# Causal mask of the wide diagonal row maxima: from matmuls on TensorE into the reduction on VectorE

## The chip, the core and the metric

The kernel runs on one core of one Trainium2 chip. A core has five engines that run side by side and wait for each other through semaphores: TensorE (PE in the profile; PEld is its weight load), VectorE (DVE), ScalarE (ACT), GpSimd (POOL) and SyncE (SP), which here only issues DMAs. The metric is the device time of one execution in microseconds (us), the median over several runs.

## The reference

The program is a small language model tower over 2048 tokens with width 192: an embedding, causal softmax attention with 12 heads of width 16, a soft mixture of experts, linear attention, and a mixture of experts with top-2 routing, each on a layer norm and with a residual. The change touches the first attention alone:

```
scores = einsum('bhid,bhjd->bhij', q, k) * norm      # 12 heads, 2048 x 2048
scores = where(causal, scores, -inf)
attn   = softmax(scores, axis=-1)
out    = einsum('bhij,bhjd->bhid', attn, v)
```

The softmax needs the maximum of each row over the keys that the causal mask leaves. The kernel computes these maxima in a pass of its own.

## The kernel before, in words

The first attention is `softmax_attention`. Its work is cut into 12 steps (`STEPS`): three groups `g` of four heads, and in each four chunks `c` of 512 queries; the last group takes its chunks from the widest to the narrowest. The four heads of a group are two pairs; the two heads of a pair lie on two halves of the 128 rows of TensorE, so that their two matmuls run side by side into two PSUM banks.

For each step there are four kinds of work, in one order for all engines:

- A *max unit* makes scores with queries on the 128 partitions: for a tile of 128 queries, one pair (or both), and a chunk of up to 512 keys, matmuls of line 782 write two PSUM banks, and VectorE takes the maximum of each row (line 856), one reduction per bank. In the diagonal chunk, the unit reaches as far as the tile's own keys, so it is 128, 256, 384 or 512 keys wide; its last 128 columns are half masked. Units of 128 and 256 keys hold both pairs; units of 384 and 512 keys, called wide here, hold one pair. There are 4 wide diagonal units in a step, 48 in all, with 96 reductions. The mask is added by four matmuls of line 758 (`add_mask`), with a constant matrix against an identity, into the same banks.
- A *turn* transposes the 16 negated maxima of each row (line 797); VectorE copies them to SBUF (line 874), and four small DMAs place them as two further rows below the queries. Thereby the later scores come out with the maximum taken off. Ahead of it stand three small dependent operations of VectorE (lines 864, 867, 869), the chain.
- A *score unit* makes scores the other way round, with keys on the partitions (line 816), again with masks (line 758) on the diagonal, and ScalarE takes the exponential (line 895).
- *Values* are the products of these with v (line 842).

Max units, turns and score units share seven PSUM banks. A unit may start when its banks have been read: by VectorE (semaphore `slot_read`) or ScalarE (`exped`). Each of the three engines works through its list strictly in order.

The order is written by a planner, `attention_order`. It keeps a clock for TensorE, VectorE and ScalarE with fixed prices in ns, asks at each step which of the four kinds could start first (with small handicaps), and takes that. The banks of a unit are chosen by it as well. In it a diagonal unit costs TensorE 290 (both pairs) or 200 (one pair) more. The max units stand in a fixed order among themselves and may run ahead of the scores by two steps; what the planner decides is how the four kinds interleave.

The masks come from `constants` as bf16, loaded in `embed`. Each stage of the program is a block of its own that all engines leave together, so the time of a stage adds to the whole.

Of the kernel before, what the change touches and what calls it, by code (L numbers as in the profile page):

```python
# [11 lines left out]
ALU = mybir.AluOpType  # L12
# [3 lines left out]
P = 128  # L16
# [5 lines left out]
QW = 512  # L22
# [35 lines left out]
MASKED = -1.0e30  # L58
# [14 lines left out]
def constants():  # L73

    p, f = np.arange(P)[:, None], np.arange(P)[None, :]
    c = np.zeros((P, C_ALL), np.float32)
    c[:, C_ID:C_ID + P] = p == f
    c[:, C_TRI:C_TRI + P] = p <= f
    c[:, C_ONE:C_ONE + P] = 1
    c[:, C_IOTA:C_IOTA + CAP] = np.arange(CAP)  # L80
    c[:, C_PIDX] = np.arange(P)
    c[:, C_SEL4:C_SEL4 + HG] = p == HROW * np.arange(HG)[None, :] + DK0
    c[:, C_RANK:C_RANK + E] = np.arange(E, 0, -1)
    c[:, C_TILE:C_TILE + NT] = np.arange(1, NT + 1)[None, :]
    c[:, C_SPARE] = S // 2 + np.arange(P)

    c[:, C_SHIFT] = [HSTACK <= row % DB < HSTACK + SHIFT_ROWS for row in range(P)]

    pos = np.arange(S, dtype=np.float32)[:, None]
    even = np.arange(0, D, 2, dtype=np.float32)  # L90
    exponent = -(even / np.float32(D)) * np.float32(math.log(10000.0))
    angle = pos * np.exp(exponent.astype(np.float64)).astype(np.float32)
    pe = np.stack([np.sin(angle), np.cos(angle)], axis=-1).reshape(S, D).astype(np.float32)


    halves = [np.float32(p == f), np.where(f > p, MASKED, 0), np.where(p > f, MASKED, 0)]
    masks = np.concatenate([np.tile(x[at * DB:(at + 1) * DB], (2, 1)) for x in halves for at in range(2)], axis=1)


    place = np.zeros((P, 4 * P), np.float32)  # L100
    row = np.arange(P)
    for m in range(2):
        for at, part in enumerate(PIECES[m]):
            place[row, (2 * m + part) * P + DB * (row % (2 * DK0) // DK0) + at * DK0 + row % DK0] = 1
    return c, pe, masks.astype(np.float32), place


class Core:
# [124 lines left out]
def embed(nc, k, a, att, loads):  # L233
# [18 lines left out]
    with nc.Block() as block:  # L252
        @block.sync
        def _(sp):
            sp.dma_start(tok, a["x"].to_broadcast([VOCAB, S])).then_inc(landed, 16)
            sp.dma_start(k.cst[:, :], a["consts"]).then_inc(landed, 16)

            sp.dma_start(masks, a["masks"]).then_inc(masks_landed, 16)
            sp.dma_start(place, a["place"].rearrange("p (t n) -> p t n", n=DB)).then_inc(place_landed, 16)

            sp.wait_ge(landed, 16 * 2)
            for x in loads:
                x.load(sp)

        @block.gpsimd
        def _(pool):
# [196 lines left out]
def attention_order():  # L463
# [25 lines left out]
    while vi < len(slot_of):  # L489
# [21 lines left out]
        if kind == "max":  # L511
# [2 lines left out]
            _, pairs, kc, width = unit  # L514
            diagonal = kc == STEPS[s][1]
            cols = width * len(pairs)
            pe = when + ISSUE * len(pairs) + diagonal * (290 if len(pairs) == 2 else 200)
            drain = when + LAT + cols / 2.4 + diagonal * (290 if len(pairs) == 2 else 200)
            for bank in at:
                dve = max(dve, drain + SEM) + 73 + cols / 0.96  # L520
                bank_free[bank], held_by[bank] = dve + 87 + SEM, "max"
# [175 lines left out]
def softmax_attention(nc, k, att):  # L697
# [7 lines left out]
    JT = HG * TPQ  # L705
    SCALE = DK0 ** -0.5
    pmax = k.sb("pmax", [P, 2, TPQ, HG, NQ])
    negm = k.sb("negm", [P, 2, HG, TPQ])
    mparts = k.sb("mparts", [P, 2, HG, SHIFT_ROWS, TPQ], F32R)
    mT = k.sb("mT", [SHIFT_ROWS * JT, 2, P], F32R)  # L710
# [24 lines left out]
    with nc.Block() as block:  # L735
# [12 lines left out]
        def _(te):  # L748
# [23 lines left out]
            for what, s, arg, banks in order:  # L772
                g, c = STEPS[s]
                if what == "max":
# [4 lines left out]
                    for at, pair in enumerate(pairs):  # L779
                        for i in range(2):  # L780
                            rows = slice(DB * i, DB * i + HSTACK)
                            mm = nc.tensor.matmul(k.PS[:, banks[i], at * width:(at + 1) * width], qs[rows, 2 * g + pair, qt * P:(qt + 1) * P],  # L782
                                                  ks[rows, 2 * g + pair, kc * QW:kc * QW + width], start=at == 0, stop=not diagonal,
                                                  skip_group_check=diagonal)
                    if diagonal and len(pairs) == 2:
                        mm = add_mask(banks, lambda ps: ps[:, 0:2 * width].rearrange("p (a n) -> p a n", a=2)[:, :, width - P:width], 1)
                    elif diagonal:
                        mm = add_mask(banks, lambda ps: ps[:, width - P:width], 1)
                    mm.then_inc(slot_made, 1)
                    for bank in banks:  # L790
                        n_reads += 1
# [54 lines left out]

        @block.vector
        def _(dve):
            for i, (what, s, arg, banks) in enumerate(slot_order):
                dve.wait_ge(slot_made, i + 1)  # L850
                if what == "max":
                    qt, pairs, kc, width = arg
                    row = pmax[:, s % 2, qt % TPQ]
                    for half, bank in enumerate(banks):
                        heads = slice(half, HG, 2) if len(pairs) == 2 else slice(2 * pairs[0] + half, 2 * pairs[0] + half + 1)
                        nc.vector.tensor_reduce(row[:, heads, kc], k.PS[:, bank, 0:width * len(pairs)].rearrange("p (a n) -> p a n", n=width),  # L856
                                                AX.X, ALU.max).then_inc(slot_read, 1)
                    if reads[i + 1] == reads_to_max[s]:
# [1172 lines left out]
def program(nc, a, out):  # L2031
    with ExitStack() as ctx:
        k = Core(nc, ctx)
        w_router = Weights(nc, k, "w_router", a["L1_ffn_w_router"])
        with k.room():
            slots = Slots(nc, k, a)
            mlp = mlp_weights(k, a)
            with k.room():
                att = {
                    "wo": k.sb("wo0", [P, 2, D]),  # L2040
                    "masks": k.sb("masks", [P, 3, 2, P], BF16),
                    "v": k.sb("v0", [P, NT, VROW]),
                    "qs": k.sb("qs", [P, NPAIRS, S]),
                    "ks": k.sb("ks", [P, NPAIRS, S]),
                }
                att["wo_loads"] = Loads(k.nc, k.sem("wo0_landed"), [
                    (att["wo"][:, 0, :], a["wo0"][0:P, :]), (att["wo"][DB:P, 1, :], a["wo0"][P:D, :])])
                with k.room():
                    k.rows(0)
                    att["place"] = k.sb("head_place", [P, 4, P], F32R)  # L2050
                    att["parts"] = k.sb("qk_parts", [P, RING, 2, QW], F32R)
                    w = [Weights(nc, k, f"w0_{m}", a[f"w{m}0"]) for m in "qkv"]
                    with k.room():
                        embed(nc, k, a, att, loads=w)
                    layernorm(nc, k, splits=w)
                    softmax_project(nc, k, w, att)
                with k.room():
                    att["o"] = k.sb("o0", [P, NG, S])
                    with k.room():
                        softmax_attention(nc, k, att)  # L2060
                    with k.room():
                        softmax_out(nc, k, att, loads=[slots, mlp["loads"]])
# [58 lines left out]
def laid_out(inputs):  # L2121

    arrays = {}
    for name, x in inputs.items():
        x = np.asarray(x)
        arrays[_HOST.get(name, name)] = np.ascontiguousarray(x.T) if name in _HOST else np.ascontiguousarray(x)
    arrays["L0_ffn_scale"] = arrays["L0_ffn_scale"].reshape(1, 1)
    arrays["consts"], arrays["pe"], arrays["masks"], arrays["place"] = constants()
    return arrays


# [13 lines left out]
```

## Time and profile before

| | |
|---|---|
| median of 3 runs | 846.03 us (845.88 to 847.41) |
| profiled execution, its own time | 845.97 us |
| its span in the profile | 843.9 us |
| PE busy | 718.5 us, 85% of the span |
| DVE busy | 564.2 us, 67% |
| ACT busy | 448.6 us, 53% |
| POOL busy | 115.5 us, 14% |
| first attention | 87.7 to about 415 us of the span |

The span is the profiled execution without 2.1 us around it. Busy shares are averages over stages of different kinds; for a change in one stage the rows of that stage count. A row of a wait tells the engine, the line that waited, the engine and line that released it, the time in total and how often. PE waits show mostly on PEld, since the weight load goes first.

### The profile page before, as it was taken

The numbers are of one execution on the slowest core, as the hardware profiler recorded it, in microseconds if no ns is written. First come the engines' busy times: TensorE is split into PE (matmuls) and PEld (weight loads), VectorE is DVE, ScalarE is ACT, GpSimd is POOL, SyncE is SP. The second block draws the span as 40 slices with busy tenths as digits, with TensorE's granted clock in tenths as the row PEclk, the third lists the DMA queues.
The fourth block names the chain that finished last, engine by engine and source line by source line (L and its number), as shares of the span: only waits on it lengthen the run. The fifth ranks groups of instructions, "written<-read, shape, count | busy, mean of one in ns | idle before, by whom it ended". The sixth has DMA issues, their size and how long they took to land. (4 is left out here: it accounts for less than half of the span.)

```text
span 843.9 us, 13985 instructions
## 1 busy us (share of the span) xinstructions
PE 718.5 (85%) x5199; PEld 496.7 (59%) x5199; DVE 564.2 (67%) x1269; ACT 448.6 (53%) x941; POOL 115.5 (14%) x91
## 2 busy tenths in 40 slices
PE   5598688889999999999966878999862999999992
PEld 4475443343443434342563767989732899999992
DVE  5746898897999989880186195046657765666651
ACT  0455244556777767779735237822252654556540
POOL 0300000000000000000004010000034015555553
PEclk9899569797999999999998769999975989999997
DMA  6000000000000000000110000000031035456534
GB/s 175 1 1 0 9 2 1 1 3 2 2 2 2 2 1 3 2 2 2 17 23 25 2 1 10 1 2 2 1 95 46 1 106 100 95 107 123 97 37 99
DMA packets 28989, 25.33 MB, mean 30 GB/s; under 512 B 7312, under 2 KB 26646, under 8 KB 28822
## 3 DMA queue, kind: packets, MB, share of 16 engines
q1 hardware_dynamic: 19660, 18.10, 7.7%
q0 software_dynamic: 6912, 4.72, 5.3%
q10 hardware_dynamic: 2352, 1.63, 0.7%
q8 instruction: 43, 0.70, 0.3%
q14 instruction: 22, 0.18, 0.1%
HBM read 17.95 MB, written 7.86 MB: 31 GB/s over the span
## 5 line engine op out<-in xcount | busy, mean ns | idle before, releaser
L856 DVE TENSOR_REDUCE pmax<-PS 128x1 f32<-128x512 f32 (+3 forms) x432 | 252.4, 652 | 30.4 <-PE PS L782 19.2
L895 ACT ACTIVATE probs<-PS 128x512 f32<-128x512 f32 x408 | 212.3, 612 | 97.9 <-PE PS L816 66.2
L782 PE MATMUL PS<-ks,qs 48*128 48x512 f32 (+2 forms) x480 | 107.2, 477 | 11.9 <-DVE pmax L856 7.2
L842 PE MATMUL PS<-probs,v 128*32 128x512 f32 (+1 forms) x960 | 115.2, 562 | 1.5 <-ACT o L898 1.4
L816 PE MATMUL PS<-qs,ks 50*128 50x512 f32 (+1 forms) x480 | 96.3, 439 | 10.0 <-DMA qs<-mT 5.3
L782 PEld LDWEIGHTS PS<-ks,qs 48*128 48x128 f32 x480 | 48.4, 206 | 94.0 <-DVE pmax L856 51.6
L1799 POOL DMA_INDIRECT row_sums<-expert_out,slot_index x48 | 78.2, 1630 | 114.4 <-DVE expert_out L1885 81.0
L341 POOL TENSOR_SCALAR xn<-h,mv,rstd 128x192 f32<-128x192 f32 x8 | 9.4, 1184 | 514.6 <-DVE rstd L370 403.3
L816 PEld LDWEIGHTS PS<-qs,ks 50*128 50x128 f32 x480 | 47.8, 199 | 48.4 <-ACT probs L895 18.3
L1837 PE MATMUL PS<-wo_parts,hid_high 128*128 128x384 f32 x240 | 70.2, 362 | 6.0 <-issue 4.9
L1838 PE MATMUL PS<-wo_parts,hid_low 128*128 128x192 f32 x240 | 60.1, 251 | 0.0
L1892 DVE SCALAR_TENSOR_TENSOR hid_low<-PS,hid_high 128x320 fp32r<-128x320 f32 x96 | 45.1, 488 | 22.4 <-ACT hid_high L1991 21.9
L221 PE MATMUL PS<-xin_high,wi_high 128*128 128x320 f32 x192 | 60.0, 319 | 0.0
L221 PE MATMUL PS<-xin_high,wi_low 128*128 128x320 f32 x192 | 59.1, 316 | 0.0
L758 PE MATMUL PS<-masks 64*128 64x128 bf16 (+1 forms) x528 | 49.9, 265 | 0.0
L1837 PEld LDWEIGHTS PS<-wo_parts,hid_high 128*128 128x128 f32 x240 | 45.0, 188 | 8.0 <-issue 6.6
L2001 ACT ACTIVATE expert_out<-PS,slot_gates 128x192 f32<-128x192 f32 x40 | 16.8, 421 | 60.0 <-PE PS L1838 60.0
L1991 ACT ACTIVATE hid_high<-PS 128x320 fp32r<-128x320 f32 x96 | 39.9, 439 | 14.4 <-PE PS L221 13.4
L1838 PEld LDWEIGHTS PS<-wo_parts,hid_low 128*128 128x128 f32 x240 | 45.8, 191 | 0.0
L415 PE MATMUL PS<-cst,xn 128*128 128x128 f32 x64 | 23.1, 373 | 22.7 <-ACT xn L399 21.9
L1885 DVE SCALAR_TENSOR_TENSOR expert_out<-PS,slot_gates,expert_out 128x192 f32<-128x192 f32 x40 | 16.7, 417 | 33.0 <-ACT expert_out L2001 32.7
L842 PEld LDWEIGHTS PS<-probs,v 128*32 128x32 f32 x960 | 20.0, 109 | 31.8 <-issue 17.7
(265 smaller groups left out, 1285.6 us busy)
## 6 DMA issues: line engine op xcount, KB each, us to landing
wo<-in_L_ffn_wo SPq DMA_DIRECT2D x8, 576.0 KB, 4.6
wi<-in_L_ffn_wi SPq DMA_DIRECT2D x8, 384.0 KB, 3.5
wi<-in_L_ffn_wi SPq DMA_DIRECT2D x16, 192.0 KB, 4.2
xn<-in_pe ACTq DMA_DIRECT2D x4, 384.0 KB, 6.1
row_sums<-h SPq DMA_DIRECT2D x2, 768.0 KB, 9.3
out<-row_sums SPq DMA_DIRECT2D x2, 768.0 KB, 5.7
qs<-mT SPq DMA_DIRECT2D x48, 4.0 KB
row_sums<-expert_out,slot_index POOLq DMA_INDIRECT x48, 3.5
```

Source lines behind the costliest of these rows:

```text
L221: last = nc.tensor.matmul(out, w, x, start=i == 0, stop=i == len(pairs) - 1)
L758: mm = nc.tensor.matmul(out, att["masks"][rows, 0, half, :], moving, start=False, stop=half == 1, skip_group_check=True)
L782: mm = nc.tensor.matmul(k.PS[:, banks[i], at * width:(at + 1) * width], qs[rows, 2 * g + pair, qt * P:(qt + 1) * P], ks[rows, 2 * g + pair ...
L816: mm = nc.tensor.matmul(k.PS[:, banks[i], at:at + n], ks[rows, 2 * g + pair, kt * P:(kt + 1) * P], qs[rows, 2 * g + pair, c * QW + start:c ...
L842: mm = nc.tensor.matmul(k.PS[HROW * j:HROW * (j + 1), B_PV, start:start + cols], v[:, kt, row:row + HROW], probs[n % PROBS][:, j, at:at + ...
L856: nc.vector.tensor_reduce(row[:, heads, kc], k.PS[:, bank, 0:width * len(pairs)].rearrange("p (a n) -> p a n", n=width), AX.X, ALU.max).th ...
L895: nc.scalar.activation(dst, src, ACT.Exp, scale=SCALE).then_inc(exped, 1)
L1799: nc.gpsimd.indirect_dma_start(moe["sums"][half], bass.IndirectOffsetOnAxis(index[:, e, at:at + 1], 0), eo[:, e % 2, s, :], None, compute_ ...
L1837: mm(out, hh[:, t, rows], wop[:, e % 2, t].rearrange("p k d -> p (k d)"), start=t == 0, stop=False, skip_group_check=True)
L1838: last = mm(out[:, 0:D], hl[:, t, rows], wop[:, e % 2, t, 0, :], start=False, stop=t == NF - 1, skip_group_check=True)
L1892: nc.vector.scalar_tensor_tensor(hl[:, t, s * SH:(s + 1) * SH], k.PS[:, n % RING, 0:SH], 0.0, f(hh[:, t, s * SH:(s + 1) * SH]), ALU.max, A ...
L1991: nc.scalar.activation(hh[:, t, s * SH:(s + 1) * SH], k.PS[:, n % RING, 0:SH], ACT.Relu).then_inc(hid_high, 1)
```

## The change

VectorE adds the mask while it takes the maximum, in the wide diagonal units alone. A new constant `reach` (128 x 512 float32, zero but for its last 128 columns) is made on the host and loaded by one more DMA of 256 KB on SyncE's queue in `embed`. For the 96 reductions, `tensor_tensor_reduce` adds the slice of `reach` to the bank, writes the sum back to the same bank, and leaves the row maximum in `pmax`. The four mask matmuls of such a unit go. The narrow diagonal units, and all masks of the score units, stay as they were. The planner no longer charges TensorE for the mask of a wide unit, and charges VectorE as before; its order comes out different.

```diff
+    reach = np.zeros((P, QW), np.float32)
+    reach[:, QW - P:] = np.where(f > p, MASKED, 0)
...
+            sp.dma_start(att["reach"][:, :], a["reach"]).then_inc(att["reach_landed"], 16)
...
-            pe = when + ISSUE * len(pairs) + diagonal * (290 if len(pairs) == 2 else 200)
-            drain = when + LAT + cols / 2.4 + diagonal * (290 if len(pairs) == 2 else 200)
+            masking = 290 if diagonal and len(pairs) == 2 else 0
+            pe = when + ISSUE * len(pairs) + masking
+            drain = when + LAT + cols / 2.4 + masking
...
                     if diagonal and len(pairs) == 2:
                         mm = add_mask(banks, lambda ps: ps[:, 0:2 * width].rearrange("p (a n) -> p a n", a=2)[:, :, width - P:width], 1)
-                    elif diagonal:
-                        mm = add_mask(banks, lambda ps: ps[:, width - P:width], 1)
...
+            dve.wait_ge(att["reach_landed"], 16)
             for i, (what, s, arg, banks) in enumerate(slot_order):
...
+                        if kc == STEPS[s][1] and len(pairs) == 1:
+                            nc.vector.tensor_tensor_reduce(k.PS[:, bank, 0:width], k.PS[:, bank, 0:width], reach[:, QW - width:QW], 1.0, 2 * MASKED,
+                                                           ALU.add, ALU.max, accum_out=row[:, heads, kc]).then_inc(slot_read, 1)
+                            continue
```

VectorE's list at the first step, where all units are diagonal; before, with the reductions of the narrow units (128x2) and of the wide ones (128x1), then the chain:

```order
L856 TENSOR_REDUCE pmax<-PS 128x2 x4
L856 TENSOR_REDUCE pmax<-PS 128x1 x8
L864 TENSOR_REDUCE negm<-pmax 128x4x4
L867 CAST mparts<-negm 128x4x4
L869 TENSOR_TENSOR mparts<-negm,mparts 128x4x4
```

And now, from the same place on:

```order
L864 TENSOR_REDUCE pmax<-PS 128x2 x4
L861 ISA PS,pmax<-PS,reach 128x384
L861 ISA pmax 128x1
L861 ISA PS,pmax<-PS,reach 128x384
L861 ISA pmax 128x1
```

Each of the eight wide reductions has become two instructions: one over the 384 or 512 columns, which writes PSUM too, and one that writes a single column to `pmax`.

TensorE's list in the second half of step 1's max units (782), with scores (816), masks (758) and values (842) of step 0 in between; before:

```order
L782 MATMUL PS<-ks,qs 128x384 x2
L758 MATMUL PS<-masks 128x128 x4
L816 MATMUL PS<-qs,ks 128x128 x2
L816 MATMUL PS<-qs,ks 128x384 x2
L758 MATMUL PS<-masks 128x256 x4
L782 MATMUL PS<-ks,qs 128x512 x2
L816 MATMUL PS<-qs,ks 128x256 x4
L758 MATMUL PS<-masks 128x2x128 x4
L782 MATMUL PS<-ks,qs 128x512 x2
L842 MATMUL PS<-probs,v 32x512 x4
L782 MATMUL PS<-ks,qs 128x512 x2
L758 MATMUL PS<-masks 128x128 x4
```

And now (787 is the max unit, 819 the score, 763 the mask, 845 the values):

```order
L787 MATMUL PS<-ks,qs 128x384 x2
L845 MATMUL PS<-probs,v 32x512 x4
L787 MATMUL PS<-ks,qs 128x512 x2
L819 MATMUL PS<-qs,ks 128x128 x2
L819 MATMUL PS<-qs,ks 128x384 x2
L763 MATMUL PS<-masks 128x256 x4
L787 MATMUL PS<-ks,qs 128x512 x2
L819 MATMUL PS<-qs,ks 128x256 x4
L763 MATMUL PS<-masks 128x2x128 x4
L787 MATMUL PS<-ks,qs 128x512 x2
L845 MATMUL PS<-probs,v 32x128 x4
L845 MATMUL PS<-probs,v 32x384 x4
```

The mask behind the wide max unit is gone, and values of step 0 stand earlier among the max units of step 1. Shifts of this kind, by one to three units, go through all steps.

## Rows read from the trace of the kernel before

**Rows 1.** Windows of the first attention: us, busy and count by engine, PEclk, DMA share, GB/s
```profile
87.70:212.00 124.30, 107.78 (x779) 50.50 (x783) 108.69 (x203) 58.60 (x111) 0.00 (x0) 0.77 0.01 3
212.00:378.30 166.30, 159.57 (x1350) 67.35 (x1342) 150.59 (x276) 124.13 (x240) 0.00 (x0) 0.99 0.01 2
378.30:415.00 36.70, 34.95 (x335) 12.34 (x335) 0.62 (x3) 35.34 (x71) 0.00 (x0) 1.00 0.01 2
```

**Rows 2.** Waits, 87.7 to 378.3 us: who waited for whom, us, times, longest
```profile
PEld PS L782 <- DVE pmax L856: 51.6, 73, 1.7
PEld PS L782 <- ACT probs L895: 24.2, 32, 0.8
DVE pmax L856 <- PE PS L782: 19.2, 31, 2.0
...
DVE pmax L856 <- PE PS L758: 10.4, 16, 2.9
...
PEld PS L842 <- ACT probs L895: 8.9, 31, 0.6
PEld PS L816 <- DVE pmax L856: 7.8, 22, 0.7
...
PEld PS L797 <- ACT probs L895: 5.8, 7, 1.1
...
PEld PS L816 <- ACT probs L895: 5.3, 13, 1.1
```

**Rows 3.** Waits, 378.3 to 416 us
```profile
PEld PS L816 <- ACT probs L895: 13.0, 17, 0.8
```

**Rows 4.** Groups by shape, whole run: busy, mean ns of one, idle before
```profile
L856 DVE TENSOR_REDUCE pmax<-PS 128x1 f32<-128x512 f32 x336 | 207.9, 681 | 21.2 <-PE PS L782 19.2 <-PE PS L758 1.4
...
L856 DVE TENSOR_REDUCE pmax<-PS 128x1 f32<-128x384 f32 x48 | 23.8, 549 | 3.4 <-PE PS L758 3.4
...
L666 DVE TENSOR_TENSOR qk_parts<-PS,qk_parts 128x512 fp32r<-128x512 f32 x16 | 11.0, 689 | 23.6 <-ACT qk_parts L686 20.6 <-PE PS L636 2.6
```

**Rows 5.** Timeline 249 to 256 us: start, length, engine, line, operation, idle before
```profile
252.70 3.68 DVE L856 TENSOR_REDUCE pmax<-PS 128x1 f32<-128x512 f32 x6 [0.59 <-PE PS L782]
...
254.50 0.39 PE L816 MATMUL PS<-qs,ks 50*128 50x512 f32 x2
...
254.73 0.29 PE L758 MATMUL PS<-masks 64*128 64x128 bf16 x4
...
254.83 0.53 PE L816 MATMUL PS<-qs,ks 50*128 50x128 f32 x4
```

**Rows 6.** Timeline 372 to 384 us
```profile
373.71 0.48 PE L782 MATMUL PS<-ks,qs 48*128 48x512 f32 x2
...
374.03 0.29 PE L758 MATMUL PS<-masks 64*128 64x128 bf16 x4
...
374.13 1.02 PE L816 MATMUL PS<-qs,ks 50*128 50x512 f32 x4
...
378.08 0.18 DVE L864 TENSOR_REDUCE negm<-pmax 128x16 f32<-128x16 f32 x1
```

**Rows 7.** Timeline 87 to 100 us
```profile
94.66 0.18 DVE L864 TENSOR_REDUCE negm<-pmax 128x16 f32<-128x16 f32 x1
94.88 0.17 DVE L867 CAST mparts<-negm 128x16 fp32r<-128x16 f32 x1
95.09 0.17 DVE L869 TENSOR_TENSOR mparts<-negm,mparts 128x16 fp32r<-128x16 f32 x1
95.18 2.48 DVE L856 TENSOR_REDUCE pmax<-PS 128x1 f32<-128x512 f32 x4
```

**Rows 8.** Timeline 0 to 12 us, SyncE's queue
```profile
9.66 1.73 SPq L200 DMA_DIRECT2D w_v<-in_wv  x3
```

**Rows 9.** The page's DMA issues: KB each, median us to landing
```profile
xn<-in_pe ACTq DMA_DIRECT2D x4, 384.0 KB, 6.1
```

More of the change, by code:

```diff
@@ L104, in constants @@
             place[row, (2 * m + part) * P + DB * (row % (2 * DK0) // DK0) + at * DK0 + row % DK0] = 1
-    return c, pe, masks.astype(np.float32), place
+    return c, pe, masks.astype(np.float32), place, reach
 class Core:
@@ L707, in softmax_attention @@
     pmax = k.sb("pmax", [P, 2, TPQ, HG, NQ])
+    reach = att["reach"]
     negm = k.sb("negm", [P, 2, HG, TPQ])
@@ L782, in _ @@
                             mm = nc.tensor.matmul(k.PS[:, banks[i], at * width:(at + 1) * width], qs[rows, 2 * g + pair, qt * P:(qt + 1) * P],
-                                                  ks[rows, 2 * g + pair, kc * QW:kc * QW + width], start=at == 0, stop=not diagonal,
-                                                  skip_group_check=diagonal)
+                                                  ks[rows, 2 * g + pair, kc * QW:kc * QW + width], start=at == 0, stop=not diagonal or len(pairs) == 1,
+                                                  skip_group_check=diagonal and len(pairs) == 2)
                     if diagonal and len(pairs) == 2:
                         mm = add_mask(banks, lambda ps: ps[:, 0:2 * width].rearrange("p (a n) -> p a n", a=2)[:, :, width - P:width], 1)
-                    elif diagonal:
-                        mm = add_mask(banks, lambda ps: ps[:, width - P:width], 1)
                     mm.then_inc(slot_made, 1)
@@ L2041, in program @@
                     "masks": k.sb("masks", [P, 3, 2, P], BF16),
+                    "reach": k.sb("reach", [P, QW]),
                     "v": k.sb("v0", [P, NT, VROW]),
@@ L2047, in program @@
                     (att["wo"][:, 0, :], a["wo0"][0:P, :]), (att["wo"][DB:P, 1, :], a["wo0"][P:D, :])])
+                att["reach_landed"] = k.sem("reach_landed")
                 with k.room():
@@ L2127, in laid_out @@
     arrays["L0_ffn_scale"] = arrays["L0_ffn_scale"].reshape(1, 1)
-    arrays["consts"], arrays["pe"], arrays["masks"], arrays["place"] = constants()
+    arrays["consts"], arrays["pe"], arrays["masks"], arrays["place"], arrays["reach"] = constants()
     return arrays
```

## The prediction

> **What bounds the kernel now.** I read the windows of the first attention first, since the change touches this stage alone and every engine leaves it together. They show three stretches [rows 1]. From 87.7 to 212 us TensorE is busy 107.8 of 124.3 us and VectorE 108.7, at a mean granted clock of 0.77, so part of it runs at 1.2 GHz. From 212 to 378.3 us TensorE is busy 159.6 of 166.3 us (96%) at 0.99, and VectorE 150.6 (91%). After 378.3 us VectorE is done and TensorE and ScalarE share the rest, ScalarE with 35.3 of 36.7 us. So the reader must not take the 96% at its word: the length of a matmul contains its pipeline, and two engines are near full at once.
>
> The waits tell which of the two sets the pace, and they are read second [rows 2]. In the first two stretches TensorE's weight loads wait 51.6 + 7.8 = 59.4 us for a bank that VectorE's maximum frees. For ScalarE they wait 24.2 + 8.9 + 5.8 + 5.3 = 44.2 us. VectorE waits for TensorE 19.2 + 10.4 = 29.6 us. Of these three, 133.2 us in all, VectorE is what is waited for in 45%, ScalarE in 33% and TensorE in 22%. I use these shares as weights: a microsecond that is added on VectorE shows in the time with about 0.45, one saved on TensorE with about 0.22. That is a choice, not a measurement; its ends are 0 and 1 for each. For the first weight there is a check: VectorE has 290.6 us in the two stretches and idles for TensorE in 29.6 us of them, one tenth, so it has little room to hide additions in, and the true weight can well be higher. After 378.3 us nothing of VectorE counts, TensorE waits for ScalarE there [rows 3], and no wide max unit is left; that tail of 37 us keeps its length.
>
> **What goes on TensorE.** 48 wide units lose four mask matmuls each. In the timeline a score unit of two 512-column matmuls starts at 254.50, its masks at 254.73 and the next unit at 254.83 [rows 5]: the masks take 0.10 us. At a wide max unit the starts are 373.71, 374.03 and 374.13 [rows 6]: 0.42 us in all, where the matmuls alone took 0.23 in the row before, so the masks cost 0.19 with the gap ahead of them. Ends: 0.10 and 0.19; I take 0.18, since the second is the shape that goes. 48 x 0.18 = 8.6 us (ends 4.8 and 9.1). The unit's bank is also ready for VectorE this much earlier, but that matters only where VectorE idles: the reductions that waited for masks on units of 384 columns idled 3.4 us and on single 512 units 1.4 us [rows 4], 4.8 us at most.
>
> **What comes on VectorE.** 96 reductions, 48 of 384 columns and 48 of 512, become an operation with two inputs and a second instruction that writes the maximum. The first part: a reduction over 512 columns takes 681 ns, a two-input operation from PSUM and SBUF over 512 columns 689 ns [rows 4]. I take 0.01 us for it; writing PSUM in place is in no row, and is a rival below. The second part is in no row either. What bounds it are the small operations of the chain [rows 7]: the last of them, which nothing behind it waits for, starts at 95.09 and the next reduction at 95.18, 0.09 us; those that wait for their forerunner start 0.22 and 0.21 us apart. The long reductions agree with a small fixed part: six in 3.68 us [rows 5] are (3.68 - 0.68) / 5 = 0.60 us from start to start, and between 384 and 512 columns a reduction grows by 132 ns [rows 4], 1.03 ns a column, so 0.60 - 0.53 = 0.07 us is left beside the columns. The read of the maximum needs what the operation ahead of it left, but in the engine itself, without a semaphore. Nearest is the row of 0.09; I take 0.12 for a part of the dependence. Ends 0.07 and 0.22. Together 96 x (0.01 + 0.12) = 12.5 us (ends 96 x 0.07 = 6.7 and 96 x 0.23 = 22.1).
>
> [...]
>
> **What moves.** The order changes by a few units in all steps: the planner sees TensorE 0.2 us cheaper at a wide unit and does not charge VectorE's second instruction. So it offers VectorE max units a little faster than VectorE can take them. Behind a max unit that waits for its bank, scores and values wait in TensorE's list as well, and ScalarE behind them. I put nothing on this by itself; it is a reason to keep the first weight. The load of `reach` stands behind the loads of w_v, issued by about 11.4 us [rows 8]; four loads of 384 KB took 6.1 us each to land [rows 9], and VectorE needs `reach` at 87.7 us. It costs nothing, with some 70 us of cover; without the cover it would be of the order of those 6 us. VectorE's one added wait has all its reductions behind it, but ends at once.
>
> **The sum.** The profiled execution has 843.9 us of span and 2.1 us around it, 845.97 us, which stands 0.06 below the median of the runs. 12.5 x 0.45 = +5.6 us for VectorE, 8.6 x 0.22 = -1.9 us for TensorE: +3.7 us. 846.0 + 3.7 = 849.7; I say 850.
>
> **Rivals.**
>
> *TensorE sets the pace; faster.* For it: 96% busy from 212 us on [rows 1], and VectorE's 29.6 us of idle time [rows 2] could swallow all of the 12.5 us. Then the 8.6 us of masks come off in full: 837, or about 841 if half of it comes through. Against it: the 59.4 us of bank waits on VectorE, twice what VectorE waits. It decides only if the second instruction weighs next to nothing: with my weights the break-even is at 1.9 / (0.45 x 96) = 0.044 us for the two parts together, below every row.
>
> [...]
>
> *The second instruction waits for the first to drain.* Its price is the 0.21 us of the dependent chain [rows 7] and VectorE, now without idle time, sets the pace: 96 x 0.22 = 21.1 us at a weight of 0.6 is 12.7, less 1.9: 857. Each of these instructions would also hold its bank longer, which is what TensorE already waits for.
>
> *In-place PSUM traffic slows the columns.* No row of VectorE reads and writes PSUM at once. If reading and writing the same bank took turns, each column would cost 1.03 ns more: 48 x 0.40 + 48 x 0.53 = 44.6 us, at a weight of 0.9 for an engine that then sets the pace: +40, 886. Nothing in the profile speaks for it but that no row excludes it.
>
> A word on the clock: with the masks gone TensorE does less in the first stretch, where the granted clock is already 0.77 [rows 1], and could be granted 2.4 GHz later. But while VectorE sets the pace, a slower TensorE costs less than its own time. I keep this inside the range.
>
> **How the numbers follow.** Changes within 0.2% (1.7 us) are what a measurement of this kernel can't tell from none. The forecast, 848 to 854, has 0.44; the drain case, 854 to 862, 0.19; the PSUM case 0.05; cancelling 0.18; faster 0.14. So slower 0.68, same 0.18, faster 0.14. For 8 in 10 the range leaves out the PSUM case and the better part of the faster one: 845 to 861.
>
> **What would show each step.** The page of the changed kernel should show 192 fewer mask matmuls (336 in place of 528), 96 operations over 384 or 512 columns at about 560 and 690 ns, and 96 small ones; the starts of two such operations in a row should be 0.72 us apart at 512 columns and not 0.60. VectorE's waits for TensorE should fall from 29.6 us towards 20, and TensorE's waits for VectorE's maxima rise above 59.4. VectorE's last maximum, now at 378.1 us [rows 6], should end near 382, and the tail behind it stay at 37 us. I am wrong if VectorE's maxima end earlier than 378 us (TensorE set the pace), if the long operation takes well over 700 ns (PSUM), or if the tail changes its length (the order then matters by itself).

## The result and the profile after

The changed kernel took 861.69 us in the median of four runs (858.15 to 862.53), the kernel before 846.15; the ratio is 1.0139, with a 95% interval of 1.0093 to 1.0184 (an estimate from the single times, not the quotient of the medians). Measured again (12 runs, beside 29 of before) it took 858.07 us, ratio 1.0085 (1.0048 to 1.0122). By these ratios it is slower both times, by 7 to 12 us. The forecast was 850 and slower.

The profiled execution took 858.15 us and has a span of 855.2 us, 11.3 us more than before. The windows say where they are: attention up to VectorE's last maximum, attention behind it, all later stages, and, among these, the linear attention, whose code is the same. Columns as in [rows 1]:

```profile
87.10:377.90 290.80, 263.14 (x1901) 112.98 (x1901) 263.86 (x572) 179.77 (x343) 0.00 (x0) 0.87 0.01 2
377.90:419.00 41.10, 37.88 (x369) 13.47 (x367) 0.81 (x4) 39.29 (x79) 0.00 (x0) 1.00 0.01 2
419.00:855.20 436.20, 362.83 (x2419) 326.63 (x2419) 251.62 (x673) 196.50 (x458) 107.27 (x75) 0.88 0.23 48
...
442.00:459.50 17.50, 9.48 (x38) 6.30 (x39) 13.53 (x44) 7.74 (x21) 4.67 (x5) 0.60 0.20 58
556.80:618.60 61.80, 57.60 (x464) 52.36 (x464) 37.76 (x144) 14.59 (x47) 0.00 (x0) 0.94 0.01 1
```

The same stretches of the kernel before, cut at the same instructions:

```profile
87.70:378.10 290.40, 267.21 (x2125) 117.85 (x2125) 259.11 (x477) 182.53 (x350) 0.00 (x0) 0.89 0.01 2
378.10:415.70 37.60, 35.12 (x337) 12.34 (x335) 0.79 (x4) 36.13 (x73) 0.00 (x0) 1.00 0.01 2
415.70:843.90 428.20, 354.09 (x2419) 320.02 (x2419) 251.59 (x673) 196.25 (x458) 106.96 (x75) 0.90 0.24 49
438.60:456.10 17.50, 8.71 (x38) 5.72 (x39) 13.55 (x45) 7.67 (x21) 4.61 (x5) 0.74 0.21 57
552.50:611.10 58.60, 54.42 (x464) 49.33 (x464) 37.65 (x144) 14.53 (x47) 0.00 (x0) 1.00 0.01 2
```

The attention grew from 328.0 to 331.9 us, by 3.9 us where 3.7 were forecast. But the growth is not where it was forecast: VectorE's last maximum ends at the same time (378.1, 377.9), and the tail behind it went from 37.6 to 41.1 us, with 79 operations on ScalarE in place of 73. And 8.0 us lie in stages that nothing touched, where TensorE's granted clock fell. Read in windows of 1 us, it stood at half clock there (0.50) for 106 us in place of 86: the linear attention ran at full clock before (1.00) and at 0.94 after, 3.2 us longer with the same 464 matmuls. The layer norm (from 438.6 us before, from 442.0 after) already shows it, 0.60 against 0.74, at the same length. What the two clocks mean for a matmul stands in the timeline of the kernel before: of 512 columns (line 221), they start at 39.16, 39.59 and 40.02 us at 0.50, and at 50.04, 50.27 and 50.50 us at 1.00. So one takes 0.43 us at half clock, 1.2 columns a ns, which the prediction and the expectations write as 1.2 GHz, and 0.23 us at full.

VectorE's new operation in the trace of the changed kernel, first by shape, then in the timeline of the first step (columns as in [rows 4] and [rows 5]):

```profile
L861 DVE CUSTOM_DVE_ANT_0 PS<-PS,reach 128x512 f32<-128x512 f32 x48 | 31.9, 722 | 1.9 <-PE PS L787 1.8
...
L861 DVE CUSTOM_DVE_ANT_0 PS<-PS,reach 128x384 f32<-128x384 f32 x48 | 25.3, 587 | 1.6 <-PE PS L787 1.6
...
L861 DVE DVE_READ_ACCUMULATOR2_ANT pmax<- 128x1 f32 x96 | 13.5, 140 | 0.0
```

```profile
92.99 0.14 DVE L861 DVE_READ_ACCUMULATOR2_ANT pmax<- 128x1 f32 x1
92.99 0.73 DVE L861 CUSTOM_DVE_ANT_0 PS<-PS,reach 128x512 f32<-128x512 f32 x1
...
93.64 0.14 DVE L861 DVE_READ_ACCUMULATOR2_ANT pmax<- 128x1 f32 x1
93.64 0.73 DVE L861 CUSTOM_DVE_ANT_0 PS<-PS,reach 128x512 f32<-128x512 f32 x1
94.29 0.14 DVE L861 DVE_READ_ACCUMULATOR2_ANT pmax<- 128x1 f32 x1
94.29 0.73 DVE L861 CUSTOM_DVE_ANT_0 PS<-PS,reach 128x512 f32<-128x512 f32 x1
```

The read of one maximum starts in the same moment as the next long operation, and the starts are 0.65 us apart, 0.05 more than for the plain maximum. The busy time of the read, 13.5 us, is no cost by itself. From 384 to 512 columns the operation grows by 135 ns, 1.05 ns a column against 1.03 for the plain maximum [rows 4]: writing PSUM in place adds no more than 0.02 ns to a column.

The waits of the first 290 us:

```profile
PEld PS L787 <- DVE pmax L864: 46.6, 66, 1.7
...
DVE pmax L864 <- PE PS L787: 16.8, 28, 1.4
...
PEld PS L787 <- DVE pmax L861: 12.7, 17, 1.7
...
PEld PS L819 <- DVE pmax L864: 8.9, 20, 0.9
...
DVE pmax L864 <- PE PS L763: 4.9, 6, 1.5
...
PEld PS L819 <- DVE pmax L861: 3.6, 7, 0.8
...
DVE PS L861 <- PE PS L787: 3.4, 8, 1.2
```

TensorE's waits for VectorE's banks rose from 59.4 us [rows 2] to 46.6 + 12.7 + 8.9 + 3.6 = 71.8 us, and VectorE's waits for TensorE fell from 29.6 to 16.8 + 4.9 + 3.4 = 25.1 us. Both went the way that was forecast, the second by half as far.

### The profile page after: what moved, and what is told of

Its sections match the earlier page's. It is cut to its first block and busy times, and to the rows that moved or that the text cites. A ratio compares the mean times of both kernels' runs of the same rounds, so it can differ in the third digit from the quotient of the medians.

```text
span 855.2 us, 13699 instructions
## 1 busy us (share of the span) xinstructions
PE 724.8 (85%) x5007; PEld 498.8 (58%) x5007; DVE 569.0 (67%) x1365; ACT 449.2 (53%) x941; POOL 115.9 (14%) x91
## 5 line engine op out<-in xcount | busy, mean ns | idle before, releaser
L864 DVE TENSOR_REDUCE pmax<-PS 128x1 f32<-128x512 f32 (+2 forms) x336 | 200.6, 662 | 22.6 <-PE PS L787 16.8
L787 PE MATMUL PS<-ks,qs 48*128 48x512 f32 (+2 forms) x480 | 109.0, 487 | 12.8 <-DVE pmax L864 6.6
L787 PEld LDWEIGHTS PS<-ks,qs 48*128 48x128 f32 x480 | 49.6, 212 | 99.4 <-DVE pmax L864 46.6
L223 PE MATMUL PS<-xin_high,wi_high 128*128 128x320 f32 x192 | 59.4, 316 | 0.0
L861 DVE CUSTOM_DVE_ANT_0 PS<-PS,reach 128x384 f32<-128x384 f32 (+1 forms) x96 | 56.9, 654 | 3.5 <-PE PS L787 3.4
```

Source lines behind the costliest of these rows:

```text
L223: last = nc.tensor.matmul(out, w, x, start=i == 0, stop=i == len(pairs) - 1)
L861: nc.vector.tensor_tensor_reduce(k.PS[:, bank, 0:width], k.PS[:, bank, 0:width], reach[:, QW - width:QW], 1.0, 2 * MASKED, ALU.add, ALU.ma ...
```

## The experiments

In the single times of these kernels there are groups, 7 to 8 us apart. Beside the experiments the kernel before was run 82 times: 50 runs at 844.8 to 848.7 us, 32 at 852.9 to 854.9, nothing between. So each row below gives both groups, beside one profile's attention (to the end of its last copy on ScalarE) and the rest of the span. A median over such groups says how often each came up, and no difference of 2 us should be read from it. Profiles of one and the same attention differ as well: its first stretch, up to VectorE's last maximum, took 289.9 to 292.3 us in the five profiles of kernels whose attention does the work of before. A difference of about 2 us between two profiles is within that.

| kernel | attention | rest | single times, us (runs) |
|---|---|---|---|
| before | 328.0 | 428.2 | 844.8 to 848.7 (50), 852.9 to 854.9 (32) |
| constant alone | 327.9 | 429.0 | 845.5 to 847.6 (8), 853.8 (2) |
| new order alone | 327.7 | 428.9 | 844.8 to 846.5 (9), 854.1 (1) |
| new operation, masks kept, old order | 332.7 | 436.4 | 848.0 to 849.5 (5), 855.1 to 858.6 (4), 863.2 (1) |
| new operation, masks gone, old order | 334.9 | 436.4 | 856.4 to 861.9 (4) |
| masks gone, plain maximum, new order | 329.4 | 432.5 | 848.0 to 851.8 (6), 857.1 to 860.4 (6) |
| changed, masks' work added again | 336.1 | 434.8 | 852.7 (1), 860.1 to 861.8 (5) |
| changed | 331.9, 331.9 | 436.2, 437.0 | 854.1 to 863.0 (16) |

**The constant alone.** `reach` is made, loaded and waited for; masks, maxima and order are those of before.

```diff
+            sp.dma_start(att["reach"][:, :], a["reach"]).then_inc(att["reach_landed"], 16)
+            dve.wait_ge(att["reach_landed"], 16)
```

> The kernel before with the new constant alone: reach is loaded and VectorE waits for it at the head of the attention, masks, maxima and order stay as before. Theory A (in the changed kernel the attention itself grew by about 3.5 us, and the other 7.8 us are time that unchanged later stages lost to a lower granted clock, for which the constant is no cause): within 2 us of before, 844 to 848, attention 88.4 to 416.6 us as before. Rival B (the load, its semaphore or its 2 KB of SBUF per partition slow the rest): 852 to 856, with the later stages 5 to 8 us longer.

846.28 us, ratio 0.9986 (0.9946 to 1.0026). The load costs nothing, and leaves the later stages alone. Rival B falls.

**The new operation alone.**

```diff
 # changed kernel, with the planner's old prices and
+                    elif diagonal:
+                        mm = add_mask(banks, lambda ps: ps[:, width - P:width], 1)
```

> The masks stay on TensorE in the wide units and VectorE adds them once more (the doubled mask leaves the result the same); order as before. So this is the cost of the VectorE operation by itself: 96 times 0.65 instead of 0.60 us and 0.51 instead of 0.465 us, 96 x 0.05 = 4.6 us on VectorE. Theory A: the attention grows by 2 to 5 us and the later stages only by what their granted clock says. Rival C (the custom VectorE operation leaves something behind that slows later stages): later stages 5 to 8 us longer although the clock in them is as before, total 855 to 859.

852.29 us, ratio 1.0043 (0.9997 to 1.0089; the ratio leaves out the run at 863.2). The windows up to the last maximum and behind it:

```profile
87.50:382.70 295.20, 270.17 (x2125) 118.99 (x2125) 264.14 (x573) 182.89 (x350) 0.00 (x0) 0.89 0.01 2
382.70:420.20 37.50, 34.98 (x335) 12.32 (x335) 0.77 (x4) 36.00 (x72) 0.00 (x0) 1.00 0.01 2
```

The first stretch grew from 290.4 to 295.2 us at the same granted clock, 4.8 us. What was added on VectorE is about 4.6 us: 48 x 0.05 at 512 columns, and 48 x 0.045 at 384, where the starts are 0.51 us apart against 0.465. By this profile a microsecond on VectorE counts in full, where my weight was 0.45. The single times say less: the middle run of the lower group is at 848.2, some 2 us above that of before (846), and that of the upper group some 4 us above. So the weight lies between about 0.45 and 1, and these runs do not fix it. The tail is as before. Rival C falls too, by the single times: five runs ended at 848.0 to 849.5, at a mean granted clock of 0.905 to 0.909 like the short runs of before, with the custom operation in place.

**The masks gone in the old order.**

```diff
-            masking = 290 if diagonal and len(pairs) == 2 else 0
+            pe = when + ISSUE * len(pairs) + diagonal * (290 if len(pairs) == 2 else 200)
```

> The changed kernel with the planner's old prices, so the order of before: masks gone from TensorE and VectorE's new operation, nothing else moved. Against the run with both masks it shows what TensorE's 192 matmuls are worth in place. Theory A: attention 1 to 3 us longer than before, 1 to 2 us shorter than in the changed kernel; the total also by the clock. Rival D (the moved order is what costs): attention as before or shorter, at 327 us or less, and the total at 846.

858.34 us, ratio 1.0112 (1.0035 to 1.019). Rival D falls: with the old order it is not faster. Theory A's numbers missed as well: the attention took 334.9 us, 6.9 us more than before and 3.0 us more than in the changed kernel, where 1 to 3 more and 1 to 2 less were expected.

```profile
86.80:384.30 297.50, 268.71 (x1933) 113.63 (x1933) 263.85 (x573) 183.19 (x350) 0.00 (x0) 0.87 0.01 2
384.30:421.70 37.40, 34.98 (x335) 12.33 (x335) 0.79 (x4) 35.94 (x72) 0.00 (x0) 1.00 0.01 2
```

Against the kernel with both masks, the 192 matmuls are gone and the first stretch is 2.3 us longer, at a granted clock of 0.87 in place of 0.89. TensorE's saving brought nothing here, and none of the four runs is as short as the five at 848.0 to 849.5 with both masks.

**The new order alone.**

> The kernel before with the planner's new prices alone, so very nearly the order of the changed kernel, masks on TensorE and plain maxima. Theory A: attention within 1.5 us of before; total within 2 us of before unless the granted clock of the later stages falls. Rival D (the order costs): attention 3 us longer, as in the changed kernel.

845.9 us, ratio 0.9974 (0.9936 to 1.0012); the edit is the planner's part of the diff.

```profile
87.10:373.40 286.30, 261.50 (x2093) 115.14 (x2093) 259.01 (x477) 179.03 (x342) 0.00 (x0) 0.90 0.01 2
373.40:414.80 41.40, 38.17 (x369) 13.55 (x369) 0.77 (x4) 39.90 (x80) 0.00 (x0) 1.00 0.01 2
```

This is the reading I had left out. The new order lets VectorE run ahead: its last maximum comes 4.7 us earlier, of which 0.6 us are the earlier start of the attention; the first stretch is 4.1 us shorter. What stands aside for it are scores, and they are done later: 80 operations of ScalarE behind the last maximum against 73, and ScalarE, the engine that is full there (39.9 of 41.4 us), needs about 0.5 us for each. The tail is 3.8 us longer and the sum the same, 327.7 against 328.0 us. In the changed kernel this gain hides the growth of the first stretch (286.3 us here, 290.8 there), and the longer tail is what shows.

**The masks gone, plain maximum.**

```diff
-                        if kc == STEPS[s][1] and len(pairs) == 1:
-                            nc.vector.tensor_tensor_reduce(...)
-                            continue
```

> The changed kernel with a plain maximum on VectorE: the wide diagonal units are masked nowhere (their maxima run over masked columns too, so a row may be shifted by a larger value than its own maximum), order as in the changed kernel. This is the saving on TensorE alone. My step put 48 x 0.18 = 8.6 us at a weight of 0.22, 1.9 us. Theory G (the granted clock falls in the attention when the mask matmuls go, 74 us at 1.2 GHz against 61 to 65 with them): attention 327 to 330 us, no gain or a loss. Rival H (the masks' time counts once VectorE's addition is away): attention 322 to 326, total 3 to 5 us below before, run for run at equal clock of the later stages.

854.44 us, ratio 1.0063 (1.0019 to 1.0106): TensorE has 192 matmuls less, VectorE nothing more, and the kernel is slower. Against the new order alone (286.3 us, clock 0.90), the first stretch is longer:

```profile
86.90:375.10 288.20, 262.64 (x1901) 112.56 (x1901) 259.00 (x477) 179.48 (x343) 0.00 (x0) 0.87 0.01 2
```

Both groups of single times stand some 5 us above those of the new order alone. Rival H falls. Theory G (the clock falls with the masks) fits, and all the profiles together say more than this one. Read in windows of 1 us, the first stretch stands at half clock for 55 to 65 us in the seven profiles of kernels that have the wide masks on TensorE, and for 68 to 75 us in the six without them. Between two kernels that differ in the masks' matmuls alone or nearly so, it is 58 against 75 us here, and 65 against 75 us in the old order. As an estimate from these rows, 10 to 17 us at half the clock cost TensorE up to 5 to 8.5 us, about what the masks' matmuls would have saved it (8.6 us by my forecast).

**The masks' work without the masks.** Four matmuls of the same shape ahead of each wide unit:

```diff
+                    if diagonal and len(pairs) == 1:
+                        for half in range(2):
+                            for i in range(2):
+                                rows = slice(DB * i, DB * (i + 1))
+                                nc.tensor.matmul(k.PS[:, banks[i], width - P:width], att["masks"][rows, 0, half, :], att["masks"][rows, 1, half, :],
+                                                 start=half == 0, stop=half == 1)
```

> The changed kernel with four matmuls of the masks' shape put ahead of the matmuls of each wide diagonal unit, in the same bank, and overwritten by them: TensorE has the work of before again, VectorE's operation stays. Theory G (the mask matmuls kept the granted clock up; without them 74 us of the attention run at 1.2 GHz against 61): 58 to 66 us at 1.2 GHz in the attention, and single times down to 848 to 850 as with both masks, 5 us below the changed kernel's lowest, although TensorE has about 9 us more to do. Rival J (the masks' time was saved in full, the clock fell for another reason): attention 2 to 5 us longer than the changed kernel's 331.7.

860.12 us, ratio 1.0109 (1.0055 to 1.0163). Theory G, as it was put (the amount of work holds the clock up), fails its test:

```profile
87.20:382.20 295.00, 269.33 (x2093) 118.30 (x2093) 263.73 (x572) 179.29 (x343) 0.00 (x0) 0.86 0.01 2
```

The clock did not recover: 0.86, and 82 us at half clock. The first stretch is 4.2 us longer than in the changed kernel, half of what I had put on the matmuls. So the clock goes with the masks, but not because of the amount of TensorE's work alone; what it hangs on stays open. This and the two runs above do not agree on what TensorE's masks are worth: taken out behind the unit they brought a loss of 2 us twice, put in ahead of it they cost 4 us. Each is one profile, and profiles of the same attention differ: the whole of it took 327.5 to 329.9 us in five profiles of that of before (the kernels with something added behind it among them), 329.0 to 331.9 us in four of the changed one. What holds is that no run shows a gain from the saving.

### The later stages

The changed kernel again, unedited:

> The changed kernel once more, unedited, on the chip of the next three, for how its single times spread. In the profiles so far the unchanged stages behind the attention come at two lengths: about 427 us in the kernel before and with the constant alone, about 435 to 436 in the changed kernel and two others, with the granted clock lower in the linear attention and the experts. The kernel before shows two levels too, 845 to 848 and 853 to 854 us, 8 us apart. Theory E (which of the two the later stages take hangs on the moment at which the attention ends, against when the chip re-decides the clock; the change reaches them only through that): most runs at 858 to 862, some near 850. Rival F (something in the changed attention makes the later stages slow every time): no run below 857.

858.07 us. No run came near 850, as theory E had it, but there are five at 854 to 856.5, where rival F had none below 857. So neither is decided, and the following moved the later stages without touching the attention.

**Pauses.** TensorE waits at the head of the output projection for memsets on VectorE:

```diff
+            te.wait_ge(idled, 3)
+            for i in range(3):
+                if i:
+                    dve.wait_ge(idled, i)
+                nc.vector.memset(idle[:, :], 0.0).then_inc(idled, 1)
```

> The changed kernel with a pause of about 2 us of TensorE between the attention and its output projection (three memsets on VectorE that TensorE waits for). Theory E: the later stages start at another moment against the clock's decisions and more of the runs take the short length; those runs end near 852 (850 + 2), below the changed kernel's 861 although work was added; the profile then shows the stages behind the pause at 427 to 429 us. Rival F: the pause adds its 2 us everywhere, 860 to 864.

> The kernel before with a pause of about 1.4 us in the same place. Theory E: more of its runs fall to the long later stages, 855 to 856, where 8 of 25 do without the pause. Rival F: 847 to 848, the median moved by the 1.4 us and the share of long runs as before.

> The kernel before with the same pause as before, of five memsets in place of two, about 3.3 us. With two (1.3 us) no run was below 852.6, though the attention was not longer: the later stages took 436.8 us in place of 427.4. Theory E (the later stages' clock hangs on the moment at which they start, and not on how much is added): the longer pause can pass the bad moment, so part of the runs end at 848.5 to 851.5, below all with the shorter pause, and the later stages without the pause return to 427 to 429 us. Rival I (a pause of TensorE as such pulls the clock down, the longer the more): no run below 854.5.

| kernel | attention | rest | single times, us (runs) |
|---|---|---|---|
| changed, pause of 2 us | 329.0 | 438.1 | 855.9 to 856.7 (3), 863.8 to 864.7 (3) |
| before, pause of 1.3 us | 327.5 | 437.2 | 852.6 to 856.0 (6), 859.8 to 863.4 (6) |
| before, filling of 1.3 us (below) | 328.0 | 437.0 | 854.0 to 857.0 (3), 862.5 to 863.3 (3) |
| before, pause of 3.3 us | 329.9 | 438.9 | 857.4 to 857.9 (4), 865.1 to 865.6 (2) |

A pause of 1.3 us put the kernel before on 857.93 us, ratio 1.0115 (1.0074 to 1.0156): none of its 12 runs is in the lower group moved by the pause, 846 to 850. Its layer norm and linear attention read like those of the changed kernel:

```profile
439.30:456.80 17.50, 9.24 (x38) 6.21 (x39) 13.56 (x45) 7.75 (x21) 4.60 (x5) 0.60 0.23 57
554.00:615.80 61.80, 57.57 (x464) 52.27 (x464) 37.74 (x145) 14.63 (x47) 0.00 (x0) 0.94 0.01 1
```

So a delay of that size, with no new operation and no mask moved, is enough to lose about 7.5 us behind it. Two expectations of theory E missed. In the changed kernel the pause of 2 us gave no run near 852 and no short later stages; its lower runs, 855.9 to 856.7 us, are below rival F's 860 too. In the kernel before, the pause of 3.3 us did not bring the time back: no run is below 857.4 us, as rival I had it. That left it open whether the moment or TensorE's idling counts.

The table shows a third level as well. Half of the delayed runs (14 of 30 with the filling of 1.3 us) stand 7 to 8 us higher again, at 860 to 866 us, at a mean granted clock of 0.878 to 0.886, where the other delayed runs have 0.891 to 0.904 and the short runs of before 0.904 to 0.912. Every profile of a delayed kernel is of its lower group, so where the higher runs lose their time no trace shows.

**Fillings.** In place of the pause, matmuls of no use on TensorE: 2.5 us in the changed kernel, and 1.3 us in the kernel before.

```diff
+            for _ in range(3):
+                nc.tensor.matmul(k.PS[:, 7, 0:448], k.ident, o[:, 0, 0:448], start=True, stop=True)
```

> The changed kernel with about 2.2 us of matmuls of no use on TensorE (three of 448 columns in float32) at the head of the output projection, so that the later stages start later without TensorE having idled. Theory E: the moment shifts as with the pause of 2 us; if it meets the good one, runs at 851 to 854 appear, below the 854.1 that is the lowest of 16 runs of the changed kernel. Rival F (the changed attention makes the later stages slow whatever their start): 856 to 865.

> The kernel before with about 1.3 us of matmuls of no use on TensorE (three of 256 columns in float32) at the head of the output projection, where the pause of 1.3 us stood: the same shift in time, but TensorE works in it. The pauses put all 18 runs of the kernel before on the long later stages; the filling of 2.5 us put 6 or 7 of 12 runs of the changed kernel on the short ones. Theory E (the moment decides): as with the pause, few or no runs below 852. Theory K (TensorE's activity ahead of the layer norm decides: idle time there lowers the clock behind it, work holds it up): most runs at 846 to 849.5, as many short ones as without the filling or more.

The changed kernel got faster by added work: 851.36 us in the median, ratio to before 1.0026 (0.9988 to 1.0064), seven of twelve runs at 847.6 to 852.5 and five at 853.7 to 857.3, where the changed kernel had none of 16 below 854.1. The two were run on different chips, but the kernel before had 9 short runs of 17 beside the one and 16 of 29 beside the other. Rows of this kernel, attention first, then the later stages, the layer norm and the linear attention:

```profile
87.80:376.00 288.20, 260.02 (x1901) 111.16 (x1901) 263.45 (x572) 179.74 (x343) 0.00 (x0) 0.88 0.01 2
376.00:417.20 41.20, 37.93 (x369) 13.46 (x367) 0.82 (x5) 39.38 (x79) 0.00 (x0) 1.00 0.01 2
417.20:848.10 430.90, 356.25 (x2425) 321.24 (x2425) 251.55 (x673) 196.37 (x457) 106.95 (x75) 0.90 0.23 48
442.40:459.90 17.50, 8.61 (x38) 5.65 (x39) 13.55 (x45) 7.62 (x21) 4.61 (x5) 0.73 0.20 58
556.10:614.80 58.70, 54.43 (x465) 49.33 (x464) 37.67 (x145) 14.63 (x47) 0.00 (x0) 1.00 0.01 2
```

Without the 2.5 us of the filling the rest is 428.4 us, that of before. The tail of the attention is still 41.2 us: this part of the change is there, the loss behind it is gone. The filling on the kernel before did the opposite: 859.74 us, ratio 1.0136 (1.0085 to 1.0187), no run of six below 853.96, the layer norm at 0.60 and the linear attention at 0.94:

```profile
440.00:457.50 17.50, 9.45 (x38) 6.30 (x39) 13.53 (x44) 7.73 (x21) 4.67 (x5) 0.60 0.20 56
554.70:616.60 61.90, 57.61 (x465) 52.37 (x464) 37.80 (x145) 14.61 (x47) 0.00 (x0) 0.94 0.01 1
```

TensorE worked there in the 1.3 us in which it idled in the pause, with the same outcome. Theory K falls for the kernel before.

Two traces side by side show how so short a delay can act. In the profiles of the kernel before and of its filled version the clock falls and rises at the same moments all through the attention (first from 88.6 to 109.1 us, in both). Behind it both clocks fall at 440.2 us. The layer norm's operation of line 352 started at 438.6 us in the one and at 440.0 us in the other. The stretches from 440.2 us on, the kernel before first:

```profile
440.20:447.00 6.80, 3.52 (x16) 2.98 (x16) 6.51 (x27) 2.82 (x8) 2.39 (x2) 0.50 0.44 116
447.00:450.40 3.40, 2.90 (x18) 1.69 (x17) 3.30 (x8) 3.22 (x10) 0.00 (x0) 1.00 0.01 3
```

```profile
440.20:447.00 6.80, 2.17 (x9) 1.77 (x10) 5.72 (x25) 2.61 (x10) 2.39 (x2) 0.50 0.50 138
447.00:450.40 3.40, 3.37 (x16) 2.65 (x15) 3.33 (x10) 2.64 (x7) 0.00 (x0) 0.50 0.05 14
```

The kernel before had 3.52 us of TensorE's work behind it when its clock rose at 447.0 us. The filled one had 2.17 us at that moment, and its clock rose only at 450.4 us. The same reading of all 14 profiles orders them without an exception, by the time from that operation of the layer norm (line 352, or 355 where `reach` is in the kernel) to the next fall of the clock:

| next fall of the clock | kernels | later stages less the added work, us |
|---|---|---|
| 1.2 to 1.7 us behind it | before, constant alone, new order alone, changed with filling | 428.2 to 429.0 |
| 2.6 and 2.7 us behind it | plain maximum, masks' work added again | 432.5, 434.8 |
| 0.2 us ahead of it to 0.8 us behind it | the other eight, the changed kernel twice | 435.6 to 437.0 |

The two kernels of the middle row have the layer norm at 0.77, no lower than before (0.74), and the linear attention at 0.94. The changed kernel with the pause of 2 us stands at 0.5 us and the one with the filling at 1.4 us, so their difference fits the moment as well and need not be one of idling against work. In its two profiles the changed kernel stands at 0.2 and 0.4 us: there its attention ended at an unlucky moment. So the moment at which the later stages start, against the falls of the clock and to within a microsecond, goes with what they take, and both kernels can be put on either side of it by work of no use. For the 14 runs of the changed kernel without a trace it is inferred from this.

The first fall of the clock in the attention lies at 88.6 us in the kernel before, at 87.2 us in the changed one, and over the 14 profiles between 86.1 and 88.8, and the single times of one unchanged kernel fall into two groups. If the falls came at moments that have nothing to do with the kernel, a constant delay would not change how often each group comes up, which it does here (none of 24 delayed runs of the kernel before is short, against 50 of 82 without delay); why the runs favour one side, no run shows.

No version beat the kernel before. The new order alone equals it within the noise.

## Why the prediction was right, and where it was wrong

*The sign and the size.* Slower was right. 850 was too low: by the ratio the changed kernel stands at 857.9 us and inside the range, by the median of its first four runs 0.7 us above its upper end. That it lies inside is luck in part. It lies in the band of 854 to 862 that I gave to the drain case, which the runs exclude, and two thirds of the loss come from stages that my sum did not hold. That 0.2% is all that a measurement can't tell from none was too narrow too: one unchanged kernel ends 7 to 8 us apart.

*The scope of the sum, the step that failed.* I took all stages but the attention as fixed. They gave 8.0 of the profile's 11.3 us, by the clock (106 us at half clock in place of 86). I had looked for the clock in the attention alone and kept it "inside the range".

*VectorE's price.* 0.13 us for each of 96 was forecast, 12.5 us; 0.05 us is measured, below the lower end of my bound (0.07), which makes 4.6 us. I priced the read as an instruction behind another; its row begins with that of the next long operation.

*The weight of VectorE.* 0.45 forecast. One profile gives 4.8 us for 4.6 us, so near 1; the single times give 2 to 4 us. The first stretch of the changed kernel, over its four profiles, is 1.6 to 4.5 us longer than with the new order alone. So the weight stays open between 0.45 and 1. If it is near 1, as VectorE's one tenth of idle time had suggested, two errors cancel: a price over twice too high and a weight of half make 5.6 us where 4.8 were found. That the sum of the attention came near is then luck.

*TensorE's credit.* 1.9 us forecast, none found. I had put nothing on the clock in the attention. The changed kernel stood at half clock for 68 to 75 us of the first stretch in its four profiles, the kernel before, with the constant, a pause or the filling, for 55 to 65.

*The order.* Taken at nothing. In sum that is right, 327.7 against 328.0 us, but it is a gain of 4.1 us in the first stretch and a loss of 3.8 in the tail. Thus two signs that I named came out wrong, the last maximum at 382 us (377.9) and a tail of 37 us (41.1), while the attention's total came out as forecast in two profiles (3.9 us against 3.7) and at 1.0 and 1.4 us in two others. Of what was to show me wrong, the tail did change its length; the maxima ended at 377.9 us, but 290.8 us behind the start of the attention against 290.4 before, which is no gain.

*Rivals.* The PSUM case is excluded by the 1.05 ns a column (722 ns at 512 columns, where 690 were expected, is 0.03 us more), the drain case by the common starts (0.65 us apart, not 0.72 or more). Against TensorE as the pace setter stands the run with the masks gone and a plain maximum, which was slower. Gain and cost did not cancel (0.18) either: no run shows the gain. The load of `reach` cost nothing, as forecast.

## What to carry to other kernels

Before an operation is moved from one engine to another, ask what a microsecond on each of them is worth in this stage, and measure it with an edit that changes that engine alone; shares of waits left it open here. Ask also what the work that goes was doing for the clock: here 192 matmuls less brought TensorE more time at half clock (68 to 75 us against 55 to 65) and no gain. A new order of the work is judged at the end of the stage: what ran earlier here pushed 3.8 us into the tail, and the count of ScalarE's operations behind the last maximum, 80 against 73, showed it. When a profile's loss lies in code that nobody touched, read the granted clock there, run the kernel often enough to see groups in its single times, and shift the stage by a microsecond or two of work of no use before giving the loss to the change.

## What the runs showed of the hardware

- `tensor_tensor_reduce` with its maximum was two instructions on VectorE, 96 long ones and 96 reads, but the read (140 ns in its row) starts with the next long operation; the pair costs 0.65 us from start to start over 512 columns, against 0.60 for a plain maximum.
- VectorE read and wrote the same PSUM bank at 1.05 ns a column (587 ns at 384, 722 at 512), against 1.03 for a reduction that only reads it (549 and 681).
- 1.3 us of delay ahead of the later stages of the kernel before cost about 7.5 us in them, beside itself, with TensorE idle or busy in it; 2.5 us of useless matmuls lowered the median of the changed kernel by 6.7 us (on another chip).
- With the same falls of the clock up to there, 1.4 us of later start of the layer norm left the clock at 0.50 for 10.2 us in place of 6.8.
- Without the wide masks' matmuls the first stretch of the attention stood at half clock (0.50) for 68 to 75 us, with them for 55 to 65; with as many matmuls put ahead of the units it was 82 us.
- A matmul of 512 columns took 0.43 us from start to start at half clock and 0.23 us at full.
